# Graph attention and convolution in two layers: another order of the opening's queue, splits and buffers

## The edit

SyncE issues the transposes of x's group 0 ahead of group 2's load; the adjacency of block 0 goes from between the transposes of groups 2 and 3 to behind those of group 6 (first half) and 7 (second half), and the two bias loads behind that. The split x gets six buffers in place of two: the two of before, and two each in the rooms of `negs` and `U`. W1 is split into halves before `h` of groups 4 to 7 is, and the first `high_part` no longer waits for W1's transposes but for its split. On VectorE the low halves of support 4 and 5 come first, each later piece of other work between or behind.

```diff
-        xs = [PT[:, 2 + b, :].rearrange("p (s n) -> p s n", s=2) for b in range(2)]
+        spare = [PT[:, 2, :], PT[:, 3, :]] + [room[:, b * 2 * PC:(b + 1) * 2 * PC]
+                                              for room in (negs.rearrange("p w n -> p (w n)").bitcast(F16),
+                                                           U.bitcast(F16)) for b in range(2)]
+        NX = len(spare)
+        xs = [room.rearrange("p (s n) -> p s n", s=2) for room in spare]
...
@@ SyncE
             load_group(1)
+            transpose_group(0)
             load_group(2)
-            transpose_group(0)
             load_group(3)
             transpose_group(1)
             load_group(4)
-            for b, (dest, source) in enumerate(((b0_sb, b0), (b1_sb, b1))):
-                sp.dma_start(dest[:, :], ...).then_inc(b_loaded[b], 16)
             sp.dma_start(w1_sb..., w1...).then_inc(w_loaded, 16)
             transpose_group(2)
             load_group(5)
-            for h in range(2):
-                sp.dma_start(A[:, h, :], adj_halves[0, h]).then_inc(a_loaded[h], 16)
             transpose_group(3)
             load_group(6)
             transpose_group(4)
             load_group(7)
-            for g in range(5, NG):
-                transpose_group(g)
+            transpose_group(5)
+            transpose_group(6)
+            sp.dma_start(A[:, 0, :], adj_halves[0, 0]).then_inc(a_loaded[0], 16)
+            transpose_group(7)
+            sp.dma_start(A[:, 1, :], adj_halves[0, 1]).then_inc(a_loaded[1], 16)
+            for b, (dest, source) in enumerate(((b0_sb, b0), (b1_sb, b1))):
+                sp.dma_start(dest[:, :], ...).then_inc(b_loaded[b], 16)
...
@@ ScalarE
-                if g >= 2:
-                    act.wait_ge(xt_loaded[g - 2], 32)
+                if g >= NX:
+                    act.wait_ge(xt_loaded[g - NX], 32)
...
+            high_x(7)
+            act.wait_ge(w_loaded, 64)
+            nc.scalar.activation(w1_halves[0], w1_sb, ACT.Copy, scale=W1_SCALE).then_inc(w1_split, 1)
             high_h(4)
-            high_x(7)
+            high_h(5)
+            high_h(6)
+            for g in range(2, 6):
+                act.wait_ge(xt_loaded[g], 32)
             act.wait_ge(a_loaded[0], 16)
             negate(0, 0, first=True)
-            high_h(5)
+            high_h(7)
             negate(0, 1, first=True)
-            high_h(6)
             act.wait_ge(a_loaded[1], 16)
             negate(0, 2, first=True)
-            high_h(7)
             negate(0, 3, first=True)
             for h in range(2):
                 to_bytes(0, 0, h, first=True)
-            act.wait_ge(w_loaded, 64)
-            nc.scalar.activation(w1_halves[0], w1_sb, ...).then_inc(w1_split, 1)
...
-            act.wait_ge(wt_loaded, 32)
+            act.wait_ge(w1_split, 2)
             high_part(0, 0, 0, first=True)
             high_support(5)
             exps(0, 0, 2)
+            high_support(6)
             high_part(0, 0, 1)
-            high_support(6)
             exps(0, 0, 3)
+            high_support(7)
             high_part(0, 0, 2)
-            high_support(7)
             high_part(0, 0, 3)
...
@@ VectorE
-            low_h(4)
             low_x(7)
-            for g in range(5, NG):
+            dve.wait_ge(w1_split, 1)
+            nc.vector.scalar_tensor_tensor(out=w1_halves[1], ...).then_inc(w1_split, 1)
+            for g in range(NG // 2, NG):
                 low_h(g)
...
             dve.wait_ge(diagonal_ready, 2)
-            dve.wait_ge(w1_split, 1)
-            nc.vector.scalar_tensor_tensor(out=w1_halves[1], ...).then_inc(w1_split, 1)
-            for w in range(W):
-                low_support(NG // 2 + w)
-                if w < HW:
-                    check(1, w)
-                low_part(0, 0, w)
+            low_support(4)
+            low_support(5)
+            low_part(0, 0, 0)
+            low_support(6)
+            check(1, 0)
+            low_support(7)
+            low_part(0, 0, 1)
+            check(1, 1)
+            low_part(0, 0, 2)
+            low_part(0, 0, 3)
```

More of the change, by code:

```diff
@@ L250, in transpose_group @@
                 sp.wait_ge(x_high, g + 1)
-                sp.dma_start_transpose(xT[g][:, 0, :, :, :].rearrange("p r k n -> p (r k) n"), xs[g % 2][:, 0, :]
+                sp.dma_start_transpose(xT[g][:, 0, :, :, :].rearrange("p r k n -> p (r k) n"), xs[g % NX][:, 0, :]
                                        ).then_inc(xt_loaded[g], 16)
                 sp.wait_ge(x_split, g + 1)
-                sp.dma_start_transpose(xT[g][:, 1, :, :, :].rearrange("p r k n -> p (r k) n"), xs[g % 2][:, 1, :]
+                sp.dma_start_transpose(xT[g][:, 1, :, :, :].rearrange("p r k n -> p (r k) n"), xs[g % NX][:, 1, :]
                                        ).then_inc(xt_loaded[g], 16)
@@ L286, in _ @@
             load_group(4)
-            for b, (dest, source) in enumerate(((b0_sb, b0), (b1_sb, b1))):
-                sp.dma_start(dest[:, :], bass.AP(source.tensor, source.offset, [[0, P], [1, D]])
-                             ).then_inc(b_loaded[b], 16)
             sp.dma_start(w1_sb.rearrange("p (o d) -> p o d", d=D), w1.rearrange("(o p) d -> p o d", p=P)
@@ L299, in _ @@
             load_group(7)
-            for g in range(5, NG):
-                transpose_group(g)
+            transpose_group(5)
[4 more added lines that the diff above has]
+            for b, (dest, source) in enumerate(((b0_sb, b0), (b1_sb, b1))):
+                sp.dma_start(dest[:, :], bass.AP(source.tensor, source.offset, [[0, P], [1, D]])
+                             ).then_inc(b_loaded[b], 16)
             for s in range(2):
@@ L622, in high_x @@
                 act.wait_ge(x_loaded[g], 16)
-                if g >= 2:
-                    act.wait_ge(xt_loaded[g - 2], 32)
-                nc.scalar.activation(xs[g % 2][:, 0, :], x1[:, g * GR:(g + 1) * GR, :].rearrange("p r d -> p (r d)"),
+                if g >= NX:
+                    act.wait_ge(xt_loaded[g - NX], 32)
+                nc.scalar.activation(xs[g % NX][:, 0, :], x1[:, g * GR:(g + 1) * GR, :].rearrange("p r d -> p (r d)"),
                                      ACT.Copy, scale=X_SCALE).then_inc(x_high, 1)
@@ L736, in _ @@
                 to_bytes(0, 0, h, first=True)
-            act.wait_ge(w_loaded, 64)
-            nc.scalar.activation(w1_halves[0], w1_sb, ACT.Copy, scale=W1_SCALE).then_inc(w1_split, 1)
             act.wait_ge(consts, 6)
@@ L869, in low_x @@
                 nc.vector.scalar_tensor_tensor(
-                    out=xs[g % 2][:, 1, :], in0=x1[:, g * GR:(g + 1) * GR, :].rearrange("p r d -> p (r d)"),
-                    scalar=X_SCALE, in1=xs[g % 2][:, 0, :], op0=ALU.mult, op1=ALU.subtract).then_inc(x_split, 1)
+                    out=xs[g % NX][:, 1, :], in0=x1[:, g * GR:(g + 1) * GR, :].rearrange("p r d -> p (r d)"),
+                    scalar=X_SCALE, in1=xs[g % NX][:, 0, :], op0=ALU.mult, op1=ALU.subtract).then_inc(x_split, 1)
             def low_h(g):
@@ L902, in _ @@
                 low_x(g + 3)
-            low_h(4)
             low_x(7)
-            for g in range(5, NG):
+            dve.wait_ge(w1_split, 1)
+            nc.vector.scalar_tensor_tensor(out=w1_halves[1], in0=w1_sb, scalar=W1_SCALE, in1=w1_halves[0],
+                                           op0=ALU.mult, op1=ALU.subtract, accum_out=w1_guard[:, :]
+                                           ).then_inc(w1_split, 1)
+            for g in range(NG // 2, NG):
                 low_h(g)
@@ L1041, in _ @@
             dve.wait_ge(diagonal_ready, 2)
-            dve.wait_ge(w1_split, 1)
-            nc.vector.scalar_tensor_tensor(out=w1_halves[1], in0=w1_sb, scalar=W1_SCALE, in1=w1_halves[0],
-                                           op0=ALU.mult, op1=ALU.subtract, accum_out=w1_guard[:, :]
-                                           ).then_inc(w1_split, 1)
-            for w in range(W):
-                low_support(NG // 2 + w)
-                if w < HW:
-                    check(1, w)
-                low_part(0, 0, w)
+            low_support(4)
[8 more added lines that the diff above has]
+            low_part(0, 0, 3)
             dve.wait_ge(sup_split, 2 * NG)
```

## The computation

```python
# x: (4096, 256); adj: (4096, 4096), 0 or 1
node_att = softmax(x @ node_w, axis=0)
h = x @ edge_w
e = where(adj > 0, h @ h.T, NEG_BIG)
edge_att = softmax(e, axis=1)
support = x @ weight
x = layernorm(x + (adj * (node_att * edge_att)) @ support + bias)
A = adj + I
d = sum(A, axis=0) ** -0.5
Hm = (d[:, None] * A * d[None, :]) @ x
x = layernorm(x + tanh(Hm @ W.T + b))
```

## The kernel as it stood

| what | value |
| --- | --- |
| median of three timed runs | 1007.56 us (1007.49 to 1008.85) |
| profiled execution | 1006.54 us, span 1004.6 us |
| TensorE (PE) busy | 960.5 us, 96% of the span |
| VectorE (DVE) busy | 745.0 us, 74% |
| ScalarE (ACT) busy | 612.1 us, 61% |
| mean DMA rate | 181 GB/s |

### Its profile

How to read it: one execution, slowest core, us unless ns; L and a number is a source line. 1 busy time by engine, 2 the same in 40 slices (tenths; PEclk the granted TensorE clock), 3 DMA queues, 4 the chain that set the end, 5 groups by cost and what they waited for, 6 DMA issues and landing times.

```text
span 1004.6 us, 17047 instructions
## 1 busy us (share of the span) xinstructions
PE 960.5 (96%) x5248; PEld 513.2 (51%) x5248; DVE 745.0 (74%) x1878; ACT 612.1 (61%) x762; POOL 181.2 (18%) x495
## 2 busy tenths in 40 slices
PE   5789999999999999999999999999989999999984
PEld 3445555555555555555555555555444454444573
DVE  4568898898988989889898898988963544455464
ACT  4557788787888888888888878888741000000010
POOL 1002231421213313233132331322120000000000
PEclk9998999999999999999999999999989999999998
DMA  9927999989988889889998899988791244422400
GB/s 247 213 95 178 227 249 210 267 218 203 243 218 246 226 203 241 221 236 231 206 240 231 220 240 207 247 230 210 168 203 36 65 100 100 99 70 61 95 27 23
DMA packets 372033, 182.11 MB, mean 181 GB/s; under 512 B 352544, under 2 KB 361760, under 8 KB 361760
## 3 DMA queue, kind: packets, MB, share of 16 engines
q1 hardware_dynamic: 372000, 181.70, 74.1%
HBM read 72.35 MB, written 20.97 MB: 93 GB/s over the span
## 4 chain that ended last, share of the span: by engine, by line
PE 91%; DVE 4%; DMA 2%; issue 1%; ACT 1%; SPq 0%; DVEq 0%
PE s_E L435 33%; PE s_O L448 21%; PE s_E L493 19%; PE s_O L450 11%; PE s_E L485 2%; PE s_E L389 2%; PE s_E L534 2%; DMA s_M<-s_PT 2%; DMA s_A<-in_adj_dram 0%; DVE s_M L929 0%; DVE s_negs L947 0%; PE s_E L407 0%; PE s_O L407 0%; DMA s_x<-in_x_dram 0%; DVE s_sup L884 0%
## 5 line engine op out<-in xcount | busy, mean ns | idle before, releaser
L448 PE MATMUL s_O<-s_sup,s_PT 128*128 128x512 f16 x1024 | 337.4, 381 | 4.9 <-DVE s_x L1026 4.9
L435 PE MATMUL s_E<-s_hT,s_hI 128*128 128x512 f16 x1536 | 336.7, 379 | 0.9 <-DVE s_logits L888 0.9
L450 PE MATMUL s_O<-s_sup,s_PT 128*128 128x256 f16 x1024 | 280.4, 274 | 0.0
L435 PEld LDWEIGHTS s_E<-s_hT,s_hI 128*128 128x128 f16 x1536 | 150.1, 98 | 179.2 <-issue 1.3
L493 PE MATMUL s_E<-s_M,s_hT 128*128 128x512 fp8e4 x896 | 197.5, 379 | 0.1
L675 ACT ACTIVATE s_M<-s_M,s_negmax 128x1024 f32<-128x1024 f32 x128 | 145.5, 1137 | 57.0 <-DVE s_negmax L924 57.0
L448 PEld LDWEIGHTS s_O<-s_sup,s_PT 128*128 128x128 f16 x1024 | 100.6, 98 | 127.3 <-issue 7.8
L863 DVE SCALAR_TENSOR_TENSOR s_junk<-s_A 128x1024 f16<-128x1024 f32 x128 | 157.4, 1230 | 3.9 <-DMA s_A<-in_adj_dram 3.9
L917 DVE CUSTOM_DVE_ANT_0 s_M<-s_E,s_negs 128x1024 f32<-128x1024 f32 x128 | 156.4, 1222 | 0.3 <-issue 0.3
L685 ACT ACTIVATE s_M<-s_M 128x1024 f16<-128x1024 f32 x96 | 101.5, 1057 | 67.4 <-DVE s_M L929 56.1
L493 PEld LDWEIGHTS s_E<-s_M,s_hT 128*128 128x128 f16 x896 | 87.6, 98 | 100.8 <-issue 0.4
(11 more groups left out here) (123 smaller groups left out, 715.4 us busy)
## 6 DMA issues: line engine op xcount, KB each, us to landing
s_A<-in_adj_dram SPq DMA_DIRECT2D x64, 1024.0 KB, 5.1
adj<-s_U SPq DMA_DIRECT2D x16, 1024.0 KB, 5.1
s_x<-in_x_dram SPq DMA_DIRECT2D x8, 512.0 KB, 4.3
out_dram<-s_A SPq DMA_DIRECT2D x32, 128.0 KB, 1.7
s_PT<-s_M SPq DMA_TRANSPOSE x96, 4.5
s_PT<-s_X SPq DMA_TRANSPOSE x32, 4.4
s_PT<-in_L_gnn_edge_w_dram SPq DMA_DIRECT2D x1, 256.0 KB, 3.8
s_PT<-in_L_gnn_weight_dram SPq DMA_DIRECT2D x1, 256.0 KB, 4.0
```

The source lines that it names most:

```text
L435: last = nc.tensor.matmul(E[w % NE][:, half * CH:(half + 1) * CH], hI[:, b, s, k, :], hT[:, m, k, col:col + CH], start=(n == 0), stop=(n = ...
L448: nc.tensor.matmul(O[b][:, :], PT[:, w, t * P:(t + 1) * P], sup[:, j, :], start=(j == 0), stop=False)
L450: last = nc.tensor.matmul(O[b][:, 0:D], PT[:, w, PC + t * P:PC + (t + 1) * P], sup[:, j, 0:D], start=False, stop=(j == NB - 1))
```

## Forecast, written ahead of the run

TensorE, without a gap from about 82 us, was taken to bound the kernel, so block 1's scores had to start earlier. 3 us before block 0's row maximum plus 4 behind it, off 1007.56, gave 1000.6 us, range 996.6 to 1004.4.

## On the chip

New time over old: 0.9945, so faster.

The changed kernel takes 1002.73 us (median of five runs, 1001.61 to 1004.43), against 1007.56 us; the ratio is 0.9945, with a 95% interval of 0.9928 to 0.9963. That is faster by about half a per cent, and inside the predicted range, two thirds of the step that was predicted.

The account below looks back on a forecast made before the run.

Parts of the forecast that it names:

- TensorE has no gap after the opening: TensorE from about 82 us: no gap for hundreds of microseconds, so only the start of block 1's scores, 82.31 us, can move.
- The gap ahead of group 3 goes, with its slow matmuls: Projection of x's group 3: 3.75 us of gap and 1.6 us of slow matmuls go, 5.3 us in all.
- About half of that is given back at group 7: Group 7's projection: starts near 46.5 us after some 3 us idle, at a lower clock; row maximum 3 us earlier.
- The adjacency in the same queue delays the transposes behind it: SyncE's queue: group 3's transposes stood behind 2 MB of adjacency; group 7's now lie behind 1 MB, some 4 us.
- W1's late transposes, through the late adjacency, held VectorE and so TensorE: Before block 1's scores: queue held 59.00 to 67.66 us, VectorE waited 3.90 us, TensorE 4.80 us for support's low halves.
- From row maximum to block 1's scores 11 us in place of 16.6: With W1 early and support first, this span takes about 11 us, bound by ScalarE's exponentials and high halves.
- Two microseconds are given back: Block 1's scores: fourth piece waits about 1 us for PSUM behind late masks, cooled clock costs another; net 3.5 to 4.
- The way to the slower side: Group 7 starts no earlier, VectorE 3 us further behind starves block 1's and next products: 1010 us; slower, chance 0.05.

## Review

### Why the prediction was right, and where its sizes were off

The kernel went from 1007.56 to 1002.73 us, where 1000.6 was predicted. The main cause of the gain is that VectorE no longer stands still for 3.90 us at the check of the next adjacency while TensorE waits for the low halves of support. From the row maximum of block 0 to the start of block 3's scores, called the second stretch here, it now takes 55.12 us in place of 58.14. With the new order of the support halves alone, in the kernel before, it took 55.11 us and the kernel 1004.42 us. The rest comes from ahead of the row maximum, the first stretch: 1.52 us in the profiled pair. Of the 7 us predicted, 3 for the first stretch and 4 for the second, 4.5 came in that pair.

**TensorE has no gap after the opening, so what the opening gains reaches the end.** Right in the main: block 3's scores start 4.54 us earlier and the medians differ by 4.83 us. The gap-free part now begins later, as the scores of block 2 wait for VectorE once more (below).

**The gap ahead of group 3 goes, with its slow matmuls.** Right: 3.75 us of idle time and 4.34 us for a warm 2.76 went. But it only moved. With the adjacency put back ahead of group 3 the gap was 4.52 us there, none was left at group 7, and the kernel took 1003.48 us, no different within the scatter. The row maximum still came 1.33 us earlier than before the change, and the first matmul 1.64 us (10.21 for 11.85); group 0's earlier transposes and the six buffers were not tried apart.

**About half of that is given back at group 7, so the row maximum comes 3 us earlier.** The place was right, the size was not, at 1.52 us in the profiled execution. Group 7's projection started at 45.75 us, earlier than the 46.5 that was predicted, behind a gap of 3.32 us for some 3. The mis-sized term is the cooled clock behind that gap, for which the sum had left some 0.6 us (3.6 us of earlier start less the 3). It measured 2.54 us in group 7 (5.30 for 2.76) and 0.34 in the scores (10.86 for 10.52), at a granted clock of 0.50, the 1.2 GHz level. This size is partly chance: with only VectorE's order behind the row maximum put back, and so the same opening, group 7 took 4.32 us behind a gap of 3.33, the scores 10.52, and the row maximum was at 62.96 us, 2.73 us earlier than before the change. With W1 split late it was 4.23 us and 2.81 us. So in three executions the term was 1.5 to 2.9 us, where the sum had 0.6, and the stretch gained 1.5 to 2.8 us. With 13 extra matmuls in the gap the slow matmuls went, the row maximum came 3.09 us earlier than in the changed kernel's profile and the kernel took 1000.85 us, 1.88 us less by the medians. With the first half of the adjacency behind group 7 the gap itself went, and the kernel took 997.71 us. In the Trainium skill, "TensorE: Matmul & The Clock Gate", section "Wait — 56ns, not 53.3ns?", matmuls of 512 columns start 426.7 ns apart on a cold array and 215.7 ns on a warm one. The traces agree: (50.84 - 45.75) / 12 = 424 ns at a granted clock of 0.50 in the changed kernel, (48.09 - 45.49) / 12 = 217 ns at 1.00 with the extra matmuls.

**The adjacency in the same queue delays the transposes behind it.** Right: one issue took 3.94 us behind 1 MB. The Trainium skill, "DMA: Bandwidth & Descriptors", section "Two DMAs through the same engine are not ordered", says that within one queue of one DMA engine descriptors start in order though their writes may finish out of it. The traces agree as far as they show it: the gap followed the adjacency from group 3 to group 7 and vanished when it was issued behind the last group's transposes.

**W1's late transposes, through the late adjacency, held VectorE and so TensorE.** Right as a chain. The prediction priced the two remedies together, and one is enough. With W1 split late again the queue was held until 64.9 us and the second stretch took 55.12 us: with support first nothing waits for that adjacency. With W1 early and VectorE's old order the check did not wait either; block 1's scores stood behind a gap of 4.31 us, ran slowly (12.05 us for 10.52), and the stretch took 56.66 us, 1.53 of them from the slow scores. Either remedy frees VectorE from its wait, and the early split of W1 adds nothing to the new order. Whether the new order adds to the early split by more than those slow scores is not shown.

**From row maximum to block 1's scores 11 us in place of 16.6.** Right: 11.23, from 16.62.

**Two microseconds are given back: late masks and a cooled clock, 1 us each, net 3.5 to 4.** Too little was taken off: 2.37 us were given back (5.39 gained, 3.02 left net), where the sum had used a net 4. And the two are not a sum. Masks end late because three low parts now stand behind support 7, and VectorE sets the pace until block 2's last piece of scores, a second wait that the prediction did not have. In the changed kernel's profile, whose scores of block 1 ran cold (12.20 us), TensorE waited 0.53 us for masks, at block 2 only. Where they ran warm, as with the adjacency behind group 7, it waited 0.70 us at block 1's last piece and 1.34 us at block 2's. The stretch took 55.12 us in the one and 55.11 to 55.13 us in the others, so here the cooled clock cost nothing beyond the masks. The chain of work that ended last shows it (start, length, what). Before the change it is all TensorE from block 1's scores on:

```profile
82.31 10.52 PE s_E L435 x48
```

In the changed kernel it passes through VectorE until 106.29 us:

```profile
91.16 2.08 DVE s_colsum L952
...
94.59 1.55 DVE s_junk L870 x2
96.14 1.71 DVE s_M L939
...
103.45 1.23 DVE s_junk L870 x2
...
106.29 2.76 PE s_E L440 x12
```

**The way to the slower side, that group 7 starts no earlier and VectorE starves several products.** It did not come: group 7 started 4.34 us earlier. VectorE did hold TensorE up, but only until block 2's last piece of scores, and block 3's start without a wait.

### What to carry to other kernels

A bulk load that is moved back in a shared queue moves its delay to whatever stands behind it: follow the bytes to the last transfer that the busy engine needs, and put the load behind that one (here 997.71 us in place of 1002.73). Price a gap on TensorE with what the clock takes after it: about 3.3 us of idle time ahead of group 7 cost another 1.5 to 2.9 us in three executions, unless another engine set the pace behind it, as it did at block 1's scores. When a wait has two links, each of which can be cut, try either alone before both are built, and look at which engine sets the pace next, since a saving on another engine is then worth nothing.

### What the runs showed that was not expected

The same gap can leave the clock up or down. Behind a wait of 2.57 us ahead of block 1's scores, the scores took 12.20 and 12.21 us in two kernels, while in four others that had the same 2.57 us their first three pieces took 7.93 us, which is the warm pace (10.52 us for four). Behind gaps of 3.24 to 3.33 us the 12 matmuls of group 7 took 5.30 us in the changed kernel, 4.23 with W1 split late and 4.32 with VectorE's old order:

```profile
45.82 4.23 PE L394 MATMUL s_E<-s_M,s_X 128*128 128x512 f16 x12 [3.24 <-DMA s_M<-s_PT]
```

```profile
45.80 4.32 PE L394 MATMUL s_E<-s_M,s_X 128*128 128x512 f16 x12 [3.33 <-DMA s_M<-s_PT]
```

The kernels' first 12 matmuls, the same work each time, took 4.09 to 5.07 us. The Trainium skill, "TensorE: Matmul & The Clock Gate", section "What's actually happening", says that how many matmuls of one kernel run cold when it starts differs from run to run; the 4.09 to 5.07 us fit that. So a single trace gives the price of a gap to a microsecond or two, and landmarks compare kernels better than the ends of two profiled spans do.
